# Attention of a transformer layer: exponentials one step behind their row maxima

## The chip, the core and the metric

The kernel runs on one core of a Trainium2 chip. A core has five engines that run their own instruction streams and meet through semaphores: PE (TensorE, matmuls and transposes into PSUM), ACT (ScalarE), DVE (VectorE), POOL (GpSimd) and SP (SyncE, which issues transfers here). What is measured is the device time of one execution in microseconds (us). The median of three runs before the change is 1681.77 us (1679.8 to 1682.81).

## What is computed

One layer over 32 batches of 256 tokens and 128 channels: causal attention with 16 heads, a residual with a layer norm, then a mixture of 8 experts (the best 2 per token), a residual and a layer norm.

```python
att = einsum('bhcq,bhCq->bhcC', q, k) / d_query      # q, k, v: projections of x, 64 per head
att = where(causal, att, -inf)
p = softmax(att, axis=-1)
y = einsum('bhcC,bhCv->bhcv', p, v)
x1 = layernorm(x + einsum('dvh,bhcv->bcd', W, y) * c)
logits = x1 @ Wg                                      # top 2 of 8 experts, softmax over the two
out = layernorm(x1 + sum over the two experts of gate * W2(silu(W1 x1) * (W3 x1)))
```

## The kernel before

There are three phases: attention with the routing (about the first 1200 us), the experts on gathered tokens, and a last sum with a layer norm. The change lies in the first alone.

The attention phase works on **pairs of heads**: 8 pairs per batch (NP), 32 batches, 256 pairs. One **step** k starts one pair; 16 steps (two batches) are a trip, and 16 trips run as one unrolled trip, a loop of 14, and one unrolled trip with a tail of 16 more steps that drains the pipeline. `hp` is the step's place in its batch (0 to 7); `at.pair(off)` is the pair of this step plus `off`. Each engine runs its own list of work per step, strictly in the order written out in its `step` function, so that the lags between engines are set by these offsets.

The path of pair n: PE projects q and k of it one step ahead (`project`, lines 720 to 722, into PSUM tile T), ACT copies them to `qk_sb` (`qk_copy`, line 447), PE makes the scores in S (`scores`, line 734), DVE adds the mask and takes row maxima in two halves, one per head (line 589, `nmax`), ACT takes exponentials of each half into `p_sb` with their row sums (`exps`, line 496), DVE inverts the sums (`invert`, line 546), POOL scales `p_sb` (`scale`, line 386), PE transposes it (`transpose_p`, line 745, tile PT), DVE copies that out (`copy_pT`, line 553), PE multiplies by the values (`values`, line 766, tile Y), ACT copies that to `yT_sb` (`y_copy`, line 468). PE mixes the heads of a batch (`mix`, line 775), DVE, POOL and PE make the normed row x1 of it, and the routing work follows.

Two buffers matter. S has two tiles, one for even and one for odd pairs: `scores` of pair n waits until the exponentials of pair n-2 are done (`p_ready` at 4(n-1)), since they read the same tile. T is a single tile: projections, value pieces (`v_chunk`, lines 783 to 785), the transposes of x1 (line 814), the logits (line 792) and the routing's prefix sums all go through it, each copied out by ACT before the next is written.

Order within a step before the change, for step n:

- PE: wait for `qk_copy` of n, auxiliary work through T if this step has some, scores(n), transposes(n-2), project(n+1), values(n-3), and mix at hp 3.
- ACT: y_copy(n-4), copy of the auxiliary work, exps(n, first half), qk_copy(n+1), exps(n, second half).
- DVE: invert(n-1, second half), residual at hp 4, maxima(n), copy_pT(n-2, 0), invert(n, 0), copy_pT(n-2, 1), then routing work.
- POOL: x1 at hp 5, scale(n), its routing work (`scatter`, line 375: 8 indirect transfers per trip, two in each of steps 12 to 15), `split` of the next input at hp 7, the variance at hp 4.

So the exponentials of a pair run in the same step as its maxima; `p_sb` has four buffers (PB).

Of the kernel before, what the change touches and what calls it, by code (L numbers as in the profile page):

```python
# [11 lines left out]
ACT = mybir.ActivationFunctionType  # L12
AX = mybir.AxisListType

P = 128
# [15 lines left out]
def attention_phase(nc, ctx, keep, xT, x, wq, wk, wv, wz, wg, w1, w3, w2, x1_dram, slot_list):  # L31
# [12 lines left out]
    GROUPS = 2 * (C // P) * 2  # L44
    H, HD = wz.shape[:2]
    NP = H // 2
    CHOOSE, GATES, ASSIGN, SCATTER = NP, NP + 2, NP + 3, NP + 4
    VC = 4
    V_AT = {1: 0, 2: 1, 4: 2, 5: 3}
    PB = 4  # L50
    TC = C // P
    TRIPS = NB // 2
# [274 lines left out]
    def _(pool):  # L327
# [49 lines left out]

        def scale(at):

            n = at.pair(0)  # L380
            j = at.par(0)
            p = p_sb[at.par(0, PB)][:].rearrange("p (h k) -> p h k", h=2)
            for h in range(2):
                wait_alone(pool, consts, (rinv_done, n * 2 + (h + 1)))
                for c, (o, w) in enumerate(PIECES):
                    last = nc.gpsimd.tensor_tensor(p[:, h, o:o + w], p[:, h, o:o + w], rinv[j][:, h, c:c + 1].to_broadcast([P, w]),  # L386
                                                   ALU.mult)
                last.then_inc(p_scaled, 1)
# [6 lines left out]
            nc.gpsimd.tensor_tensor(xT_lo[j][:], xT_raw[j][:], xT_hi[j][:].bitcast(F32), ALU.subtract).then_inc(xt_split, 1)  # L395

        def step(at):
            if at.hp == 5 and at.has_batch(-1):
                j = at.bpar(-1)
                b = at.batch(-1)  # L400

                if not (at.first and at.kb < 3):
                    wait(pool, x1_stored[j], at.i * 16 + ((at.kb - 1) // 2) * 16)
                    wait(pool, x1T_done, b - 1)
                pool.wait_ge(cen_done, b + 1)
                nc.gpsimd.tensor_tensor(x1_cur[j][:], x1_cen[j][:], rstd[j][:].unsqueeze(2).to_broadcast([P, TC, D]),
                                        ALU.mult).then_inc(x1_ready, 1)
            if at.has(0):
                scale(at)
            if at.first:  # L410
                split_piece(at.k)
            if at.has_route(CHOOSE):
                advance(at.trip())
            if at.k % (2 * NP) >= SCATTER and at.has_route(at.k % (2 * NP)):
                for g in range(2):
                    scatter(at.trip(), (at.k % (2 * NP) - SCATTER) * 2 + g)
            if at.hp == NP - 1 and at.has_batch(2):
                split(at.batch(2), at.bpar(2), (at.i + (at.kb + 2) // 2) * 16 + 16)

            if at.hp == 4 and at.has_batch(-1):  # L420
                j = at.bpar(-1)
                b = at.batch(-1)
                wait(pool, stats_done, b + 1)
                nc.gpsimd.tensor_tensor(veps[j][:], mv[j][:, :, 1], eps[:], ALU.add).then_inc(veps_done, 1)
                pool.wait_ge(veps_done, b + 1)
                nc.gpsimd.tensor_tensor(rstd[j][:], veps[j][:], neghalf[:], ALU.pow).then_inc(rstd_done, 1)
                pool.wait_ge(rstd_done, b + 1)
                nc.gpsimd.tensor_tensor(x1_cen[j][:], r_sb[j][:], mv[j][:, :, 0:1].to_broadcast([P, TC, D]),
                                        ALU.subtract).then_inc(cen_done, 1)
# [8 lines left out]
    def _(act):  # L438
# [23 lines left out]
        def y_copy(at, off):  # L462

            n = at.pair(off)
            act.wait_ge(y_done, n + 1)
            if at.hp == 4:
                wait(act, z_step, at.batch(0))
            nc.scalar.activation(y_sb[:, at.hp_of(off)], Y, ACT.Copy).then_inc(y_evac, 1)  # L468

        def aux_copy(at):  # L470

            if at.hp == 0 and at.has_batch(-2):
                b, jt = at.batch(-2), at.bpar(-2) * TC
                act.wait_ge(logits_done, b + 1)
                wait(act, onehot_ready, at.batch_trip(-2))
                nc.scalar.activation(lg[:, jt:jt + TC], T[:, 0:TC * E].rearrange("p (t e) -> p t e", e=E), ACT.Copy).then_inc(lg_ready, 1)
            if at.v_piece() is not None:
                v_copy(at.batch(0), at.bpar(0), at.v_piece())
            if at.has_route(ASSIGN):
                act.wait_ge(prefix_done, at.trip() + 1)  # L480
                wait(act, place_ready, at.trip())
                nc.scalar.activation(counts_sb[:], T[:, 0:(GROUPS + 1) * E], ACT.Copy).then_inc(prefix_evac, 1)
            if at.hp == NP - 1 and at.has_batch(-1):
                act.wait_ge(x1T_done, at.batch(0))
                wait(act, logits_done, at.batch(-1))
                nc.scalar.activation(x1T_sb[:], T[:, 0:C], ACT.Copy).then_inc(x1T_evac, 1)

        def exps(at, h):
            n = at.pair(0)
            j = at.par(0)  # L490
            if h == 0:
                wait(act, pT_done, (n - (PB - 1)) * 2)
                wait(act, rinv_done, (n - 1) * 2)
            act.wait_ge(max_done, n * 4 + (h * 2 + 2))
            for c, (o, w) in enumerate(PIECES):
                nc.scalar.activation(p_sb[at.par(0, PB)][:, h * PH + o:h * PH + o + w], S[j][:, h * BANK + o:h * BANK + o + w], ACT.Exp,  # L496
                                     bias=nmax[j][:, h, c:c + 1], scale=-1.0,
                                     accum_out=rsum[j][:, h, c:c + 1]).then_inc(p_ready, 1)

        def step(at):  # L500
            if at.has(-4):
                y_copy(at, -4)
            aux_copy(at)
            if at.has(0):
                exps(at, 0)
            if at.has(1):
                qk_copy(at, 1)
            if at.has(0):
                exps(at, 1)
            if at.has_route(GATES):  # L510
                act.wait_ge(gap_ready, at.trip() + 1)
                wait(act, entry_ready, at.trip())
                nc.scalar.activation(egap[:], gap[:], ACT.Exp).then_inc(egap_ready, 1)
# [17 lines left out]
    def _(dve):  # L531
# [23 lines left out]
        def residual(at):  # L555

            b, j = at.batch(-1), at.bpar(-1)
            dve.wait_ge(z_step, b + 1)
            if at.has(-4):
                dve.wait_ge(y_evac, at.pair(-3))  # L560
            dve.wait_ge(xr_landed[j], (at.i + (at.kb - 1) // 2) * 16 + 16)
            wait(dve, x1_ready, b - 1)
            nc.vector.tensor_tensor(r_sb[j][:], Z.rearrange("p (t d) -> p t d", t=TC), x_res[j][:], ALU.add).then_inc(r_ready, 1)
# [10 lines left out]
            last.then_inc(stats_done, 1)  # L574

        def step(at):
            if at.has(-1):
                invert(at, -1, 1)
            if at.hp == 4 and at.has_batch(-1):
                residual(at)  # L580
            if at.has(0):

# [3 lines left out]
                for h in range(2):  # L586
                    for c, (o, w) in enumerate(PIECES):
                        s_ap = S[j][:, h * BANK + o:h * BANK + o + w]
                        nc.vector.tensor_tensor_reduce(out=s_ap, in0=s_ap, in1=mask[:, 2 * P - w:], scale=1.0, scalar=3.0e38,  # L589
                                                       op0=ALU.add, op1=ALU.min, accum_out=nmax[j][:, h, c:c + 1]).then_inc(max_done, 1)  # L590
            if at.has(-2):
                copy_pT(at, -2, 0)
            if at.has(0):
                invert(at, 0, 0)
            if at.has(-2):
                copy_pT(at, -2, 1)
            if at.hp == 4 and at.has_batch(-1):
                moments(at)
            if at.has_route(CHOOSE):
                choose_first(at.trip())  # L600
            if at.has_route(CHOOSE + 1):
                choose_second(at.trip())
            if at.has_route(GATES):
                gates(at.trip())
            if at.has_route(ASSIGN):
                assign(at.trip())

        T4 = GROUPS // 2
# [101 lines left out]
    def _(pe):  # L710
# [76 lines left out]
        def aux(at):  # L787

            if at.hp == 0 and at.has_batch(-2):
                pe.wait_ge(x1T_evac, at.batch(-2) + 1)  # L790
                for t in range(TC):
                    last = nc.tensor.matmul(T[:, t * E:t * E + E], x1T_sb[:, t * P:t * P + P], wg_sb[:], start=True, stop=True)
                last.then_inc(logits_done, 1)
            if at.v_piece() is not None:
                v_chunk(at.batch(0), at.bpar(0), at.v_piece())
            if at.has_route(ASSIGN):
# [9 lines left out]
                    last = nc.tensor.matmul(after, ones_b[:], either_b[:, t:t + 1].to_broadcast([P, GROUPS - 2 * t - 1, E]),  # L806
                                            start=False, stop=(t == GROUPS // 2 - 1), skip_group_check=True)
                last.then_inc(prefix_done, 1)
            if at.hp == NP - 1 and at.has_batch(-1):
                pe.wait_ge(x1_ready, at.batch(0))  # L810
                wait(pe, lg_ready, at.batch(-1))
                j = at.bpar(-1)
                for t in range(TC):
                    last = nc.tensor.transpose(T[:, t * P:t * P + P], x1_cur[j][:, t], ident[:])
                last.then_inc(x1T_done, 1)

        def aux_gone(at):

            if at.hp == 0 and at.has_batch(-2):
                pe.wait_ge(lg_ready, at.batch(-2) + 1)  # L820
            if at.v_piece() is not None:
                pe.wait_ge(v_evac, at.batch(0) * VC + (at.v_piece() + 1))
            if at.has_route(ASSIGN):
                pe.wait_ge(prefix_evac, at.trip() + 1)
            if at.hp == NP - 1 and at.has_batch(-1):
                pe.wait_ge(x1T_evac, at.batch(0))

        def step(at):
            if at.has(0):
# [1 line left out]
            aux(at)  # L831
            if at.has(0):
                scores(at)
            if at.has(-2):
                transpose_p(at, -2)
            if at.has(1):
                aux_gone(at)
                project(at, 1)
            if at.has(-3):
                values(at, -3)  # L840
            if at.hp == 3 and at.has_batch(-1):
                mix(at)

        pe.wait_ge(consts, 9)
# [389 lines left out]
```

## Time and profile before

| | us |
|---|---|
| median of three runs | 1681.77 |
| the profiled execution | 1680.64 |
| its span, first to last instruction | 1678.9 |
| PE busy | 1500.8 (89%) |
| POOL busy | 1044.8 (62%) |
| ACT busy | 1013.7 (60%) |
| DVE busy | 949.8 (57%) |
| attention with routing | about 0 to 1203 |
| experts | about 1211 to 1600 |
| last sum and norm | about 1600 to 1679 |

A timeline row gives the start in us, the duration, engine, line, operation, tile written and read, and how many instructions were merged; in brackets stands the idle time before it and what ended it. A busy PE is not a PE at its peak, as the ends of matmuls are modelled: the distance from start to start of the same work in following steps tells more.

### The profile page before, as it was taken

Reading aid. Unit: us, or ns where it says so; the run is one execution under the profiler, and the core shown is the slowest. Engines: PE = TensorE matmul, PEld = TensorE weight load, DVE = VectorE, ACT = ScalarE, POOL = GpSimd, SP = SyncE. Lnnn points to the kernel's source line nnn. Section 1 sums busy time; section 2 is a strip of 40 time slices with the busy share of each in tenths; the row PEclk is TensorE's granted clock in tenths of the full one; section 3 lists DMA queues with packets and bytes.
Section 4 is the critical chain, followed back from the end, with each engine's and each line's share of the span. In section 5 each row is a group of like instructions: output and inputs, shape, how many; then the busy total and the mean of one; then the engine's idle time right before and its main releaser. Section 6 shows DMA issues by size and latency. Waiting matters only on the chain. (4 is left out here: it accounts for less than half of the span.)

```text
span 1678.9 us, 43450 instructions
## 1 busy us (share of the span) xinstructions
PE 1500.8 (89%) x11448; PEld 1218.8 (73%) x11448; DVE 949.8 (57%) x4025; ACT 1013.7 (60%) x3446; POOL 1044.8 (62%) x1672
## 2 busy tenths in 40 slices
PE   6999999999999999999999999999199999999930
PEld 4777777777777777777777777776188888888830
DVE  4666667667576766667566665756333333333327
ACT  5766666666566666666666665665056666666626
POOL 6856475665657666465665646566366666666637
PEclk9999999999999999999999999999689999999975
DMA  7100000000000000000000000000022241111134
GB/s 217 33 11 11 10 10 19 10 10 10 10 10 20 10 10 10 10 10 16 13 10 10 10 10 10 10 14 5 6 48 49 50 148 49 48 47 49 45 126 186
DMA packets 67620, 58.38 MB, mean 35 GB/s; under 512 B 30736, under 2 KB 56464, under 8 KB 67472
## 3 DMA queue, kind: packets, MB, share of 16 engines
q1 hardware_dynamic: 53136, 33.79, 7.1%
q0 software_dynamic: 13184, 18.85, 4.1%
q10 hardware_dynamic: 1152, 4.19, 0.6%
q14 instruction: 106, 0.87, 0.3%
q8 instruction: 42, 0.69, 0.2%
HBM read 38.49 MB, written 18.30 MB: 34 GB/s over the span
## 5 line engine op out<-in xcount | busy, mean ns | idle before, releaser
L386 POOL TENSOR_TENSOR p_sb<-p_sb,rinv 128x256 f32<-128x256 f32 (+1 forms) x1024 | 492.5, 506 | 402.2 <-DVE rinv L546 401.5
L496 ACT ACTIVATE p_sb<-psS,nmax 128x256 f32<-128x256 f32 (+1 forms) x1024 | 423.0, 424 | 306.1 <-DVE nmax L589 304.3
L589 DVE CUSTOM_DVE_ANT_0 psS<-psS,mask 128x256 f32<-128x256 f32 (+1 forms) x1024 | 336.1, 391 | 136.1 <-PE psS L734 130.9
L553 DVE COPY pT_sb<-psPT 128x384 f32<-128x384 f32 x512 | 283.9, 554 | 9.2 <-PE psPT L745 4.8
L734 PE MATMUL psS<-qk_sb 64*128 64x256 f32 (+1 forms) x2048 | 239.9, 353 | 13.5 <-ACT qk_sb L447 13.5
L734 PEld LDWEIGHTS psS<-qk_sb 64*128 64x128 f32 x2048 | 182.4, 188 | 87.7 <-issue 39.0
L745 PE MATMUL psPT<-ident,p_sb 128*128 128x128 f32 x1536 | 231.6, 286 | 6.3 <-POOL p_sb L386 6.0
L766 PE MATMUL psYZ<-pT_sb,v_sb 128*64 128x256 f32 (+1 forms) x2048 | 225.0, 341 | 0.5 <-ACT yT_sb L468 0.5
L496 ACT ACTIVATION_READ_ACCUMULATOR p_sb<-psS,nmax 128x1 f32 x1024 | 212.7, 208 | 0.0
L745 PEld LDWEIGHTS psPT<-ident,p_sb 128*128 128x128 f32 x1536 | 165.4, 142 | 42.4 <-issue 5.7
L946 POOL DMA_INDIRECT y<-y_sb,slots x136 | 133.5, 981 | 89.9 <-ACT y_sb L972 86.1
L766 PEld LDWEIGHTS psYZ<-pT_sb,v_sb 128*64 128x64 f32 x2048 | 125.1, 137 | 73.7 <-issue 2.8
L996 DVE TENSOR_TENSOR xg_lo<-psXT,xg_hi 128x128 fp32r<-128x128 f32 x136 | 39.7, 292 | 244.3 <-ACT xg_hi L962 244.3
L546 DVE RECIPROCAL rinv<-rsum 128x2 f32<-128x2 f32 x512 | 84.9, 166 | 143.4 <-ACT p_sb L496 85.5
L468 ACT ACTIVATE yT_sb<-psYZ 128x256 f32<-128x256 f32 x256 | 102.5, 401 | 95.8 <-PE psYZ L775 87.4
L940 POOL DMA_INDIRECT xg<-x,slots x136 | 130.7, 961 | 47.6 <-issue 42.7
L447 ACT ACTIVATE qk_sb<-psT 128x512 f32<-128x512 f32 x256 | 152.0, 594 | 9.1 <-PE psT L722 9.1
L375 POOL DMA_INDIRECT slot_list<-entry,slot_u x128 | 127.7, 997 | 39.4 <-issue 29.4
L589 DVE DVE_READ_ACCUMULATOR2_ANT nmax<- 128x1 f32 x1024 | 145.5, 142 | 0.0
L1040 PE MATMUL psYO<-f,hidT_sb 128*128 x1088 | 143.8, 275 | 1.5 <-ACT hidT_sb L977 1.5
L1040 PEld LDWEIGHTS psYO<-f,hidT_sb 128*128 128x128 f32 x1088 | 132.1, 192 | 14.5 <-issue 1.9
L775 PE MATMUL psYZ<-wz_sb,yT_sb 128*128 128x128 f32 x1024 | 122.8, 279 | 0.5 <-ACT yT_sb L468 0.5
(140 smaller groups left out, 2715.8 us busy)
## 6 DMA issues: line engine op xcount, KB each, us to landing
xT_raw<-in_xT SPq DMA_DIRECT2D x32, 128.0 KB, 2.2
x_res<-in_x SPq DMA_DIRECT2D x32, 128.0 KB, 2.3
w_raw<-in_w SPq DMA_DIRECT2D x16, 256.0 KB, 5.7
x<-x_cur SPq DMA_DIRECT2D x32, 128.0 KB, 1.9
x_all<-x SPq DMA_DIRECT2D x4, 1024.0 KB, 10.9
ya<-y SPq DMA_DIRECT2D x8, 512.0 KB, 5.0
yb<-y SPq DMA_DIRECT2D x8, 512.0 KB, 5.9
out<-o ACTq DMA_DIRECT2D x8, 512.0 KB, 2.7
```

The costliest lines, as they stand in the source:

```text
L375: nc.gpsimd.indirect_dma_start(out=slot_list, out_offset=bass.IndirectOffsetOnAxis(ap=slot_u[:, g:g + 1], axis=0), in_=entry[:, g], in_off ...
L386: last = nc.gpsimd.tensor_tensor(p[:, h, o:o + w], p[:, h, o:o + w], rinv[j][:, h, c:c + 1].to_broadcast([P, w]), ALU.mult)
L447: nc.scalar.activation(qk_sb[at.par(off)][:], T[:], ACT.Copy).then_inc(qk_ready, 1)
L496: nc.scalar.activation(p_sb[at.par(0, PB)][:, h * PH + o:h * PH + o + w], S[j][:, h * BANK + o:h * BANK + o + w], ACT.Exp, bias=nmax[j][:, ...
L553: nc.vector.tensor_copy(pT_sb[at.par(off)][:, h * PH:h * PH + PH], PT[:, h * BANK:h * BANK + PH]).then_inc(pT_evac, 1)
L589: nc.vector.tensor_tensor_reduce(out=s_ap, in0=s_ap, in1=mask[:, 2 * P - w:], scale=1.0, scalar=3.0e38, op0=ALU.add, op1=ALU.min, accum_ou ...
L734: last = nc.tensor.matmul(S[j][:, h * BANK + o:h * BANK + o + w], qk_sb[j][rows, q0:q0 + P], qk_sb[j][rows, C:C + w], start=True, stop=True)
L745: last = nc.tensor.transpose(PT[:, h * BANK + oT:h * BANK + oT + P], p[:, h * PH + o:h * PH + o + P], ident[:])
L766: last = nc.tensor.matmul(Y[h * HD:h * HD + HD, t * P:C], v_sb[jb][:, t, cols], keys, start=(t == 0), stop=(t == TC - 1))
L940: nc.gpsimd.indirect_dma_start(out=xg[t % XR][:], out_offset=None, in_=x1.rearrange("b c d -> (b c) d"), in_offset=bass.IndirectOffsetOnAx ...
L946: nc.gpsimd.indirect_dma_start(out=y, out_offset=bass.IndirectOffsetOnAxis(ap=entry[:, t, 1:2], axis=0), in_=y_sb[t % YR][:], in_offset=No ...
L1040: last = nc.tensor.matmul(YO[:, 0:D], hidT_sb[t % 2][:, a * P:a * P + P], w[:, a * D:a * D + D], start=(a == 0), stop=(a == A - 1))
```

## The change

Exponentials of pair n-1 run in step n, one step behind their maxima, and all that hangs on them moves by one step: `scale`, `invert`, the transposes (lag three), `copy_pT`, the values (lag four), `y_copy` (lag five), `mix` (hp 4), residual, variance and x1. The value pieces go to hp 2, 3, 5, 6 and the transposes of x1 from hp 7 to hp 0, the logits to hp 1. The routing begins one step later; its gates are made together with the places; its 8 scatters go into three steps (13, 14, 15) as 3, 3 and 2 where they went into four as 2 each. `scores`, `project`, `qk_copy`, the maxima, and the buffers are as before.

```diff
@@ attention_phase
-    CHOOSE, GATES, ASSIGN, SCATTER = NP, NP + 2, NP + 3, NP + 4
+    CHOOSE, ASSIGN, SCATTER = NP + 1, NP + 4, NP + 5
-    V_AT = {1: 0, 2: 1, 4: 2, 5: 3}
+    V_AT = {2: 0, 3: 1, 5: 2, 6: 3}
+    SCATTERS = [(0, 3), (3, 6), (6, 8)]
@@ gpsimd: scale
-            n = at.pair(0)
-            j = at.par(0)
-            p = p_sb[at.par(0, PB)][:].rearrange("p (h k) -> p h k", h=2)
+            n = at.pair(-1)
+            j = at.par(-1)
+            p = p_sb[at.par(-1, PB)][:].rearrange("p (h k) -> p h k", h=2)
@@ gpsimd: step
-            if at.hp == 5 and at.has_batch(-1):
+            if at.hp == 6 and at.has_batch(-1):
...
-            if at.has(0):
+            if at.has(-1):
                 scale(at)
...
-            if at.has_route(CHOOSE):
+            if at.has_route(CHOOSE + 1):
                 advance(at.trip())
             if at.k % (2 * NP) >= SCATTER and at.has_route(at.k % (2 * NP)):
-                for g in range(2):
-                    scatter(at.trip(), (at.k % (2 * NP) - SCATTER) * 2 + g)
+                for g in range(*SCATTERS[at.k % (2 * NP) - SCATTER]):
+                    scatter(at.trip(), g)
...
-            if at.hp == 4 and at.has_batch(-1):
+            if at.hp == 5 and at.has_batch(-1):
@@ scalar: y_copy, aux_copy
-            if at.hp == 4:
+            if at.hp == 5:
                 wait(act, z_step, at.batch(0))
...
             if at.hp == 0 and at.has_batch(-2):
+                act.wait_ge(x1T_done, at.batch(-1))
+                wait(act, logits_done, at.batch(-2))
+                nc.scalar.activation(x1T_sb[:], T[:, 0:C], ACT.Copy).then_inc(x1T_evac, 1)
+            if at.hp == 1 and at.has_batch(-2):
...
-            if at.hp == NP - 1 and at.has_batch(-1):
-                act.wait_ge(x1T_done, at.batch(0))
-                wait(act, logits_done, at.batch(-1))
-                nc.scalar.activation(x1T_sb[:], T[:, 0:C], ACT.Copy).then_inc(x1T_evac, 1)
@@ scalar: exps, step
-            n = at.pair(0)
-            j = at.par(0)
+            n = at.pair(-1)
+            j = at.par(-1)
...
-                nc.scalar.activation(p_sb[at.par(0, PB)][:, h * PH + o:h * PH + o + w], S[j][:, h * BANK + o:h * BANK + o + w], ACT.Exp,
+                nc.scalar.activation(p_sb[at.par(-1, PB)][:, h * PH + o:h * PH + o + w], S[j][:, h * BANK + o:h * BANK + o + w], ACT.Exp,
...
-            if at.has(-4):
-                y_copy(at, -4)
+            if at.has(-5):
+                y_copy(at, -5)
             aux_copy(at)
-            if at.has(0):
+            if at.has(-1):
                 exps(at, 0)
             if at.has(1):
                 qk_copy(at, 1)
-            if at.has(0):
+            if at.has(-1):
                 exps(at, 1)
-            if at.has_route(GATES):
+            if at.has_route(CHOOSE + 2):
...
@@ vector: residual, step
-            if at.has(-4):
-                dve.wait_ge(y_evac, at.pair(-3))
+            if at.has(-5):
+                dve.wait_ge(y_evac, at.pair(-4))
...
-            if at.has(-1):
-                invert(at, -1, 1)
-            if at.hp == 4 and at.has_batch(-1):
+            if at.has(-2):
+                invert(at, -2, 1)
+            if at.hp == 5 and at.has_batch(-1):
                 residual(at)
...
-            if at.has(-2):
-                copy_pT(at, -2, 0)
-            if at.has(0):
-                invert(at, 0, 0)
-            if at.has(-2):
-                copy_pT(at, -2, 1)
-            if at.hp == 4 and at.has_batch(-1):
+            if at.has(-3):
+                copy_pT(at, -3, 0)
+            if at.has(-1):
+                invert(at, -1, 0)
+            if at.has(-3):
+                copy_pT(at, -3, 1)
+            if at.hp == 5 and at.has_batch(-1):
                 moments(at)
...
-            if at.has_route(GATES):
+            if at.has_route(ASSIGN):
                 gates(at.trip())
-            if at.has_route(ASSIGN):
                 assign(at.trip())
@@ tensor: aux, aux_gone
             if at.hp == 0 and at.has_batch(-2):
-                pe.wait_ge(x1T_evac, at.batch(-2) + 1)
+                pe.wait_ge(x1_ready, at.batch(-1))
+                wait(pe, lg_ready, at.batch(-2))
+                j = at.bpar(-2)
+                for t in range(TC):
+                    last = nc.tensor.transpose(T[:, t * P:t * P + P], x1_cur[j][:, t], ident[:])
+                last.then_inc(x1T_done, 1)
+            if at.hp == 1 and at.has_batch(-2):
+                pe.wait_ge(x1T_evac, at.batch(-1))
...
-            if at.hp == NP - 1 and at.has_batch(-1):
-                pe.wait_ge(x1_ready, at.batch(0))
...
@@ tensor: step
-            if at.has(-2):
-                transpose_p(at, -2)
+            if at.has(-3):
+                transpose_p(at, -3)
             if at.has(1):
                 aux_gone(at)
                 project(at, 1)
-            if at.has(-3):
-                values(at, -3)
-            if at.hp == 3 and at.has_batch(-1):
+            if at.has(-4):
+                values(at, -4)
+            if at.hp == 4 and at.has_batch(-1):
                 mix(at)
```

## Rows read from the trace of the kernel before

**Rows 1.** the page's part 1: busy us (share of the span), instructions

```profile
PE 1500.8 (89%) x11448; PEld 1218.8 (73%) x11448; DVE 949.8 (57%) x4025; ACT 1013.7 (60%) x3446; POOL 1044.8 (62%) x1672
```

**Rows 2.** waits, 81 to 1096 us: engine, line, releaser: total us, times, longest

```profile
ACT p_sb L496 <- DVE nmax L589: 271.7, 223, 4.0
```

**Rows 3.** timeline of PE, 589.5 to 625 us

```profile
589.73 0.92 PE L734 MATMUL psS<-qk_sb 64*128 64x256 f32 x8
...
593.02 0.50 PE L783 MATMUL psT<-wv_hi,xT_hi 128*128 128x512 f32 x1
...
593.91 0.92 PE L734 MATMUL psS<-qk_sb 64*128 64x256 f32 x8
...
596.08 0.28 PE L722 MATMUL psT<-xT_hi,wk_lo 128*128 128x256 f32 x1
596.29 0.87 PE L766 MATMUL psYZ<-pT_sb,v_sb 128*64 128x256 f32 x8
597.39 0.92 PE L734 MATMUL psS<-qk_sb 64*128 64x256 f32 x8 [0.24 <-ACT qk_sb L447]
...
605.03 0.92 PE L734 MATMUL psS<-qk_sb 64*128 64x256 f32 x8
...
624.37 0.81 PE L734 MATMUL psS<-qk_sb 64*128 64x256 f32 x6
```

**Rows 4.** timeline of all engines, 593 to 598 us: DVE and ACT

```profile
594.98 0.43 DVE L589 CUSTOM_DVE_ANT_0 psS<-psS,mask 128x256 f32<-128x256 f32 x1 [1.01 <-PE psS L734]
...
595.75 0.47 ACT L496 ACTIVATE p_sb<-psS,nmax 128x256 f32<-128x256 f32 x1 [1.14 <-DVE nmax L589]
...
596.56 0.59 ACT L447 ACTIVATE qk_sb<-psT 128x512 f32<-128x512 f32 x1
...
597.04 0.48 ACT L496 ACTIVATE p_sb<-psS,nmax 128x256 f32<-128x256 f32 x1
...
597.73 0.22 ACT L496 ACTIVATION_READ_ACCUMULATOR p_sb<-psS,nmax 128x1 f32 x1
```

**Rows 5.** timelines of PE at two trip starts and in one trip's end

```profile
151.49 0.92 PE L734 MATMUL psS<-qk_sb 64*128 64x256 f32 x8
...
643.99 0.92 PE L734 MATMUL psS<-qk_sb 64*128 64x256 f32 x8
...
1096.17 0.92 PE L734 MATMUL psS<-qk_sb 64*128 64x256 f32 x8
```

**Rows 6.** timelines of DVE and PE at one loop end

```profile
658.66 0.17 DVE L546 RECIPROCAL rinv<-rsum 128x2 f32<-128x2 f32 x1 [3.99 <-issue]
...
661.13 0.50 PE L783 MATMUL psT<-wv_hi,xT_hi 128*128 128x512 f32 x1 [2.46 <-ACT qk_sb L447]
```

**Rows 7.** timeline of PE, 443 to 450 us

```profile
445.00 1.31 PE L734 MATMUL psS<-qk_sb 64*128 64x256 f32 x8
...
448.65 0.36 PE L722 MATMUL psT<-xT_hi,wk_lo 128*128 128x256 f32 x1
```

**Rows 8.** timeline of ACT, 444 to 450 us

```profile
449.04 0.60 ACT L447 ACTIVATE qk_sb<-psT 128x512 f32<-128x512 f32 x1 [0.91 <-PE psT L722]
```

**Rows 9.** timeline of POOL, 643 to 672 us

```profile
645.50 1.04 POOL L375 DMA_INDIRECT slot_list<-entry,slot_u  x1 [0.17 <-issue]
646.84 0.97 POOL L375 DMA_INDIRECT slot_list<-entry,slot_u  x1 [0.30 <-issue]
...
650.24 1.90 POOL L386 TENSOR_TENSOR p_sb<-p_sb,rinv 128x256 f32<-128x256 f32 x4
652.31 1.04 POOL L375 DMA_INDIRECT slot_list<-entry,slot_u  x1 [0.17 <-issue]
```

**Rows 10.** timeline of PE, 1150 to 1184 us: the tail

```profile
1164.11 0.92 PE L734 MATMUL psS<-qk_sb 64*128 64x256 f32 x8
...
1177.73 3.84 PE L775 MATMUL psYZ<-wz_sb,yT_sb 128*128 128x128 f32 x32 [0.48 <-ACT yT_sb L468]
```

**Rows 11.** windows: stretch, length, busy PE, PEld, DVE, ACT, POOL, granted clock, DMA, GB/s

```profile
445.00:448.90 3.90, 3.90 (x21) 3.44 (x20) 2.49 (x12) 1.64 (x6) 3.71 (x7) 0.56 0.02 1
```

More of the change, by code:

```diff
@@ L808, in aux @@
                 last.then_inc(prefix_done, 1)
-            if at.hp == NP - 1 and at.has_batch(-1):
-                pe.wait_ge(x1_ready, at.batch(0))
[L811 to L815, printed above, removed]
         def aux_gone(at):
             if at.hp == 0 and at.has_batch(-2):
-                pe.wait_ge(lg_ready, at.batch(-2) + 1)
+                pe.wait_ge(x1T_evac, at.batch(-1))
+            if at.hp == 1 and at.has_batch(-2):
+                pe.wait_ge(lg_ready, at.batch(-1))
             if at.v_piece() is not None:
@@ L824, in aux_gone @@
                 pe.wait_ge(prefix_evac, at.trip() + 1)
-            if at.hp == NP - 1 and at.has_batch(-1):
-                pe.wait_ge(x1T_evac, at.batch(0))
         def step(at):
```

## Prediction

> **What bounds the kernel now.** I read the page's busy shares first: PE is busy for 89% of the span [rows 1], and the change touches only the attention phase, so I went to the longest waits there. The longest that this change addresses is ACT's, 271.7 us for `nmax` [rows 2]. It alone says nothing, since ACT is not the engine with the most work; whether it sets the pace is read from PE. In PE's timeline I took the distance from scores to scores over the eight intervals of one batch [rows 3]: with a value piece ahead of the scores 4.18 us (589.73 to 593.91), a plain step 3.48 (593.91 to 597.39), the mix with a value piece 7.64 (597.39 to 605.03), and the five others together 19.34 (605.03 to 624.37: two more value pieces, one plain step, so 7.50 for the step with the transposes of x1 and the one with the logits). A batch is 34.64 us. In a plain step PE has 0.24 us idle ahead of the scores, ended by `qk_sb` [rows 3]. The chain behind that wait is one loop through three engines [rows 4]: scores at 593.91, maxima from 594.98, first half of the exponentials from 595.75, `qk_copy` from 596.56 to 597.15, scores again at 597.39. So ACT's wait for `nmax` is on the path, because `qk_copy` stands behind the first half in ACT's list. The gap on PE is small because PE has about 3.2 us of work of its own in such a step.
>
> The trip is more than two batches. From 151.49 to 1096.17 there are 13 trips [rows 5], 72.67 us each, against 2 x 34.64 = 69.28: 3.4 us are lost per trip, at the loop's end. There DVE resumes 3.99 us late with nothing to wait for ("issue"), and PE idles 2.46 us [rows 6].
>
> **The change part by part.** *The exponentials.* `exps` of pair n-1 no longer wait for maxima of the same step, so `qk_copy` of pair n+1 starts when the projection is done. From the plain step: last projection matmul 596.08 + 0.28 = 596.36 [rows 3]; ACT takes it over 0.03 later where it waits for just that (448.65 + 0.36 = 449.01, copy at 449.04) [rows 7, 8]. That is 2.48 us behind the scores where it is 2.65 now (596.56 - 593.91): 0.17 earlier. Were this all, each of these steps would gain 0.17.
>
> But the exponentials are also what frees S. `scores` of pair n+1 wait for all four `p_ready` of pair n-1, and this wait is not changed. Today those are a full step old. After the change the second half of pair n-1 is the last thing ACT does in step n, behind `qk_copy` of n+1. So the wait on `p_ready` becomes the one that ends last: 2.48, then 0.48 from the start of `qk_copy` to the next exponential (596.56 to 597.04), then 0.91 until its second sum is read out (597.04 to 597.73 + 0.22) [rows 4]: 3.87. The hand-over to PE lies between 0.03 [rows 7, 8] and the 0.24 that the scores now take from the end of `qk_copy` [rows 3, 4]; three waits stand in a row there and here one is left behind the last, so I take 0.10: **3.97 us** for a plain step, bounds 3.90 and 4.11. Queued behind this wait on PE are transposes(n-3), project(n+2) and values(n-4), so everything of the next step shifts with it; ACT itself has slack, since behind the second half it has only a y copy and the first half of the next pair before the next projection is done.
>
> *Steps with auxiliary work.* A value piece fills PE between `qk_copy` and the scores (593.02 to 593.91, 0.89) [rows 3], so it covers the new wait: 4.18 - 0.17 = 4.01, just above 3.97. The transposes of x1 and the logits take less, now 7.50 together, 7.16 without the maxima; they don't cover it, so each becomes 3.97. The mix step stays 7.64, as PE works through it without a gap. A batch after: three value pieces 12.03, mix 7.64, four others 15.88, sum 35.55 against 34.64: +0.91, over the 31 batches that have all of this **+28 us** (bounds: with 3.90, 35.27 and +20; with 4.11, which then also holds the value pieces, 36.41 and +55).
>
> *Scatters and the loop's end.* The same 8 scatters now start a step later and in three steps. POOL needs 1.34 us for one (645.50 to 646.84), 2.07 for scaling a pair (650.24 to 652.31), and about 2.4 for variance and x1 in between (646.84 + 0.97 to 650.24, rounded up) [rows 9]; today the first starts 1.5 after the scores of step 13 (643.99) [rows 5, 9], after the change 1.5 after those of step 14. Count from there: three scatters end at 5.5, variance and x1 at 7.9, pair 13 scaled at 10.0, three scatters 14.0, pair 14 scaled 16.0, two scatters 18.7, the split of the input (below 0.8, from the gap that it fills) and pair 15 at 21.3. PE reaches the transposes of pair 14 in step 17, at 3 x 3.97 + about 1.2 for the second half = 13.1: 2.9 late; in the next step it is ready for pair 15 at about 20.0 and waits until 21.3. Sum **4.2 us per trip**. The late DVE is hidden in that: its inverse comes about 3.5 into step 16, at 11.5, and POOL turns to pair 14 at 14.0. So the 3.4 lost per trip today are exchanged for 4.2: +0.8 x 14 = **+11 us**. Bounds: all of it hidden, -47 (the first rival); with 1 us more or less of POOL time in the burst, -3 to +25.
>
> *The tail.* In the last trip pair 15 is scaled behind all 8 scatters, today behind 6, and the burst starts a step less a bit earlier against it: 2 x 1.34 + 3.1 = 5.8 later. The last mix waits for just that today (scores 1164.11, mix 1177.73, 13.6 later) [rows 10]. **+6 us** (0 to 6, if the drained steps absorb it).
>
> *Costed at nothing:* the routing on DVE moved by a step (it lies in steps where DVE then has over 1 us of idle time, and gates and places fall into the mix step, in which DVE waits anyway; without that cover about 1 us per trip); SP's queue, whose store of x1 and two loads wait for x1 and so go out a step later (the loads are used most of a batch later; without cover 2.2 us per batch); the start, where the first exponentials come a step later but no later than their scores (below 4 us once).
>
> *A rule weighed against the trace.* At one loop end PE had idled over 2 us, and behind it the granted clock was 0.56 for 3.9 us, which is half of its 2.4 GHz for most of it [rows 11]; from the scores to the last projection matmul went 3.65 us (445.00 to 448.65) [rows 7], against 2.17 at full clock [rows 3]: 1.48 more. With 0.24 us of idle time in a plain step the rows show no such fall [rows 3]. The Trainium skill, page "TensorE: Matmul & The Clock Gate", section "A second HAM failure mode: psum-queue depth-cycling", says that short idle times of PE between groups of matmuls, repeated each iteration, can make the clock go back and forth between its levels. By the rows at 0.24 us the sum needs no such term; by that rule the 0.9 us of idle time in each step after the change would bring one, which is the third rival.
>
> *Sum.* 28 + 11 + 6 = 45 us on the profiled execution's 1680.64 (span 1678.9 and 1.74 around it): 1725.6. It lies 1.1 below the median of the three runs, so about 1726.
>
> **The rivals.** *The loop's end heals (faster).* Exponentials and `qk_copy` no longer hang on the maxima, so DVE's late start after the branch [rows 6] costs PE nothing. If POOL's burst also reached the transposes in time, all 14 x 3.4 = 47 us come back: 1680.6 + 28 + 6 - 47 = 1667. It decides at a burst of about 4 us less than the 21.3 counted above. For it: the lag of two steps between exponentials and transposes, each step longer by 0.5. Against it: the spacing of the scatters, which today already fills POOL without a gap from 645.50 on [rows 9].
>
> *The change does only what it says.* If the second half's exponentials were not awaited, plain steps are 3.31, x1 and logits 7.16, a batch 33.45, so -37, with +11 and +6: 1661. Against it stands the order in ACT's list and the wait in `scores`; I see no way for it.
>
> *The clock falls (slower still).* PE idles 0.9 us in most steps and in the burst more at once. If that costs one step per batch at the lower clock, 31 x 1.48 = 46 more: 1772. It decides where a stretch of idle time as short as one of these brings the clock down; the fall that rows show stood behind more than 2 us.
>
> **How the numbers follow.** The forecast has 0.75, the first rival 0.07, the second 0.03, the clock 0.15. The predicted time is 1726; the forecast's own range is 1700 (bounds of the steps and of POOL both low) to 1755. To leave out no more than 2 in 10 it goes from 1697 to 1775, which takes in most of the clock's case. A measurement of this kernel tells 0.2% (3.4 us) from no change; faster than that are the two first rivals, 0.10; a mixture of a healed loop end and longer steps could fall within it, 0.02; slower has 0.88.
>
> **What would show it.** Right: the plain step about 3.97 from scores to scores, with PE's idle time ahead of them ended by ACT's `p_sb` at line 496 and no longer by `qk_sb`; ACT's wait for `nmax` nearly gone, and in its place a wait of ACT's `qk_sb` for PE's `psT`; steps with a value piece near 4.01, the mix step at 7.64; behind step 16 waits of PE's transposes for POOL's `p_sb`, over 1 us each, and the idle time ahead of the value piece there gone. Wrong: plain steps at 3.3, which would mean that the second half is not awaited; trips of 71 us, which would mean that POOL's burst is absorbed; or granted clocks well below 1.00 between the loop ends.

## The result and the profile after

The changed kernel takes 1718.73 us in the median of four runs (1717.12 to 1720.77), against 1681.44 before: a ratio of 1.0209 [1.0174, 1.0244]. It is slower, by 37 us, and the interval is clear of 1. The profiled execution is at 1717.12 with a span of 1715.4, 36.5 more than before. The prediction was 1726, with a range that holds the result. Its sum is nevertheless 8.5 us too high (45 against 36.5), and one of its three terms missed.

The page of the changed kernel: part 1, then three groups of part 5 (busy us, mean ns | idle time before them, and what ended most of it). The lines of ACT, DVE and POOL stand one higher than before.

```profile
PE 1504.2 (88%) x11448; PEld 1216.8 (71%) x11448; DVE 916.5 (53%) x4025; ACT 1017.5 (59%) x3446; POOL 1047.0 (61%) x1672
...
L497 ACT ACTIVATE p_sb<-psS,nmax 128x256 f32<-128x256 f32 (+1 forms) x1024 | 422.1, 425 | 0.1
L448 ACT ACTIVATE qk_sb<-psT 128x512 f32<-128x512 f32 x256 | 152.9, 597 | 327.4 <-PE psT L722 327.4
...
L734 PE MATMUL psS<-qk_sb 64*128 64x256 f32 (+1 forms) x2048 | 237.9, 351 | 54.2 <-ACT p_sb L497 48.2
```

PE has the same work as before [rows 1]. ACT's wait for `nmax` [rows 2] is gone, as the change says, with 0.1 us left ahead of the exponentials. In its place ACT waits for the projection, and PE stands still ahead of the scores for ACT's exponentials, where it stood 0.24 us for `qk_sb` [rows 3]. The waits of the changed kernel, from 81 to 1120 us (total us, times, longest), show the same and one thing more, the transposes' wait for POOL:

```profile
ACT qk_sb L448 <- PE psT L722: 288.1, 225, 4.1
...
PE psS L734 <- ACT p_sb L497: 40.0, 71, 0.7
...
PE psPT L745 <- POOL p_sb L387: 24.4, 42, 1.1
```

The timeline of PE in the changed kernel: a plain step, which answers to [rows 3], one loop end, which answers to [rows 5, 6], and the tail [rows 10]:

```profile
591.97 0.92 PE L734 MATMUL psS<-qk_sb 64*128 64x256 f32 x8
...
594.14 0.28 PE L722 MATMUL psT<-xT_hi,wk_lo 128*128 128x256 f32 x1
...
595.91 0.92 PE L734 MATMUL psS<-qk_sb 64*128 64x256 f32 x8 [0.69 <-ACT p_sb L497]
...
145.28 0.92 PE L734 MATMUL psS<-qk_sb 64*128 64x256 f32 x8
...
153.00 0.44 PE L794 MATMUL psT<-ident,x_cur 128*128 128x128 f32 x2 [0.54 <-POOL x_cur L407]
153.36 0.92 PE L734 MATMUL psS<-qk_sb 64*128 64x256 f32 x8
...
157.53 0.92 PE L734 MATMUL psS<-qk_sb 64*128 64x256 f32 x8
...
159.54 0.55 PE L745 MATMUL psPT<-ident,p_sb 128*128 128x128 f32 x3 [1.09 <-POOL p_sb L387]
160.47 0.55 PE L745 MATMUL psPT<-ident,p_sb 128*128 128x128 f32 x3 [0.38 <-POOL p_sb L387]
...
163.39 0.92 PE L734 MATMUL psS<-qk_sb 64*128 64x256 f32 x8
...
164.59 0.55 PE L745 MATMUL psPT<-ident,p_sb 128*128 128x128 f32 x3 [0.28 <-POOL p_sb L387]
165.53 0.55 PE L745 MATMUL psPT<-ident,p_sb 128*128 128x128 f32 x3 [0.39 <-POOL p_sb L387]
...
168.40 0.92 PE L734 MATMUL psS<-qk_sb 64*128 64x256 f32 x8
...
1193.12 0.92 PE L734 MATMUL psS<-qk_sb 64*128 64x256 f32 x8 [0.74 <-ACT p_sb L497]
...
1213.54 4.99 PE L775 MATMUL psYZ<-wz_sb,yT_sb 128*128 128x128 f32 x32 [0.48 <-ACT yT_sb L469]
```

The timeline of ACT in the same plain step, which answers to [rows 4]:

```profile
594.45 0.60 ACT L448 ACTIVATE qk_sb<-psT 128x512 f32<-128x512 f32 x1 [0.97 <-PE psT L722]
594.95 0.47 ACT L497 ACTIVATE p_sb<-psS,nmax 128x256 f32<-128x256 f32 x1
...
595.65 0.21 ACT L497 ACTIVATION_READ_ACCUMULATOR p_sb<-psS,nmax 128x1 f32 x1
```

Lay the two timelines over each other: the scores start at 591.97; the projection is through and `qk_copy` starts 2.48 later, at 594.45; the second half of the exponentials starts 0.50 behind it and its last sum is read out at 595.65 + 0.21 = 595.86; PE starts the next scores at 595.91. The step is 3.94 us long, where it was 3.48, and PE stands still for 0.69 of it.

Where the 36.5 us lie: from scores to scores a batch of the changed kernel is 4 x 3.93 or 3.94, 3 x 4.07 or 4.06, and 7.64, together 35.58 against 34.64. For 31 batches that is 29.1 (0.94 each). The last scores come at 1193.12 instead of 1164.11 [rows 10], 29.0 later, so nothing was gained or lost at the loop's ends on balance: the 13 trips from 153.36 to 1122.68 take 74.56 each, 3.4 more than two batches, and 3.4 were lost before. (In the kernel before 0.5 of these 3.4 is a lower clock: in 5 of its 13 trips the second step takes 4.9 to 6.3 instead of 4.19, at a granted clock of 0.61 to 0.81 where it was read.) The last mix comes 20.4 behind the last scores where it came 13.6 behind them (+6.8), and 0.7 lie behind the mix's start (the mix itself takes 4.99 where it took 3.84).

### The profile page after: what moved, and what is told of

It is laid out like the page before. It is cut to its first block and busy times, and to the rows that moved or that the text cites. A ratio compares the mean times of both kernels' runs of the same rounds, so it can differ in the third digit from the quotient of the medians.

```text
span 1715.4 us, 43492 instructions
## 1 busy us (share of the span) xinstructions
PE 1504.2 (88%) x11448; PEld 1216.8 (71%) x11448; DVE 916.5 (53%) x4025; ACT 1017.5 (59%) x3446; POOL 1047.0 (61%) x1672
## 3 DMA queue, kind: packets, MB, share of 16 engines
q10 hardware_dynamic: 1152, 4.19, 0.6%
## 5 line engine op out<-in xcount | busy, mean ns | idle before, releaser
L554 DVE COPY pT_sb<-psPT 128x384 f32<-128x384 f32 x512 | 276.8, 546 | 16.8 <-PE psPT L745 16.7
L734 PEld LDWEIGHTS psS<-qk_sb 64*128 64x128 f32 x2048 | 178.0, 187 | 134.6 <-ACT p_sb L497 98.0
L745 PE MATMUL psPT<-ident,p_sb 128*128 128x128 f32 x1536 | 235.6, 286 | 29.8 <-POOL p_sb L387 29.4
L766 PE MATMUL psYZ<-pT_sb,v_sb 128*64 128x256 f32 (+1 forms) x2048 | 229.1, 346 | 0.5 <-ACT yT_sb L469 0.5
L497 ACT ACTIVATION_READ_ACCUMULATOR p_sb<-psS,nmax 128x1 f32 x1024 | 217.3, 212 | 0.0
```

The lines of the kernel that those rows point to most:

```text
L497: nc.scalar.activation(p_sb[at.par(-1, PB)][:, h * PH + o:h * PH + o + w], S[j][:, h * BANK + o:h * BANK + o + w], ACT.Exp, bias=nmax[j][: ...
L554: nc.vector.tensor_copy(pT_sb[at.par(off)][:, h * PH:h * PH + PH], PT[:, h * BANK:h * BANK + PH]).then_inc(pT_evac, 1)
L734: last = nc.tensor.matmul(S[j][:, h * BANK + o:h * BANK + o + w], qk_sb[j][rows, q0:q0 + P], qk_sb[j][rows, C:C + w], start=True, stop=True)
L745: last = nc.tensor.transpose(PT[:, h * BANK + oT:h * BANK + oT + P], p[:, h * PH + o:h * PH + o + P], ident[:])
L766: last = nc.tensor.matmul(Y[h * HD:h * HD + HD, t * P:C], v_sb[jb][:, t, cols], keys, start=(t == 0), stop=(t == TC - 1))
```

## Experiments

Four kernels start from the changed kernel (e1 to e4), three from the kernel before (e5 to e7). All ratios are to the kernel before.

**e1: both halves of the exponentials ahead of `qk_copy`.** The theory: the scores wait because the half that frees S stands behind `qk_copy` in ACT's list. The rival: it is the lag of a step as such, or POOL, that makes the steps longer.

```diff
@@ scalar: step
             if at.has(-1):
                 exps(at, 0)
+                exps(at, 1)
             if at.has(1):
                 qk_copy(at, 1)
-            if at.has(-1):
-                exps(at, 1)
```

> The changed kernel with one edit: ACT does both halves of the exponentials of pair n-1 ahead of the copy of q and k of pair n+1, where the changed kernel has the copy between the halves. Theory (the S tile is freed late, because the second half stands behind that copy): the wait of the scores for the exponentials goes, the plain step falls from 3.94 to about 3.3, a step with a value piece stays near 4.0, the mix step at 7.64; POOL's burst at the loop's end then has less time to hide in, so a trip of 71.9 us where the changed kernel has 74.6. Time about 1680. Rival (the longer steps come from the moved auxiliary work, the longer lags or PE's clock): plain steps stay at 3.9 and the time near 1717.

Measured: 1677.58 us (1671.69 to 1678.33), ratio 0.9958 [0.9934, 0.9981]. Plain steps 3.32, the mix 7.64, steps with a value piece 4.07. PE's own waits of e1, 81 to 1120 us (a third, of 2.5 us, comes once):

```profile
PE psPT L744 <- POOL p_sb L387: 27.6, 44, 1.3
PE psT L793 <- POOL x_cur L407: 14.0, 13, 1.1
```

The wait of the scores for `p_sb` has gone altogether, and a plain step is 0.62 shorter than in the changed kernel. So the lag doesn't make the steps longer; the place of the second half in ACT's list does. What is left to lose is at the loop's end: the steps there are 4.69, 3.94, 6.05 and 5.01 in 7 of 13 trips (in the other 6 the third takes 7.35 to 7.54 and the fourth is at its 4.07), and a trip is 72.20 where two of its batches make 67.7. That is POOL, on which PE now waits for `p_sb` and `x_cur`.

**e2: the scatters spread.** One scatter in each of steps 13 to 15 and of the first five steps of the next trip, nothing else.

```diff
@@ gpsimd: step
-            if at.k % (2 * NP) >= SCATTER and at.has_route(at.k % (2 * NP)):
-                for g in range(*SCATTERS[at.k % (2 * NP) - SCATTER]):
-                    scatter(at.trip(), g)
+            for g in range(GROUPS):
+                later, place_in = divmod(SCATTER + g, 2 * NP)
+                if at.k % (2 * NP) == place_in:
+                    t = at.i + (at.k // (2 * NP) - 1 - later)
+                    if not isinstance(t, int) or 0 <= t < TRIPS:
+                        scatter(t, g)
```

(POOL's second trip is unrolled as well, as its scatters belong to the trip before.)

> The changed kernel with one edit: POOL issues its 8 scatters of a trip one per step, in steps 13 to 15 and in the first five of the next trip, where the changed kernel has 3, 3 and 2 in steps 13 to 15 (POOL's second trip is unrolled for that). Theory (POOL's burst sets the loss at the loop's end of the changed kernel and hides DVE's late start): the waits of the transposes for p_sb go, about 0.8 us per trip is left for DVE's late start, a trip is 71.9 us instead of 74.6; with a shorter tail the time is about 1672. Rival (DVE's late start sets that loss, as in the kernel before): a trip stays near 74.5, and only the tail gets shorter, about 1710.

Measured: 1663.11 us (1659.47 to 1664.07), ratio 0.9882 [0.9835, 0.9929]. The plain steps stay at 3.93, but all trips of the loop are 71.18 or 71.19, which is two batches of 35.58 and nothing more. PE has a single wait of its own between 81 and 1120 us in e2:

```profile
PE psS L745 <- ACT p_sb L508: 44.7, 88, 0.7
```

So POOL's burst of scatters was the whole of the loop's end in the changed kernel, and the last mix now comes 12.3 behind the last scores instead of 20.4. DVE's late start after the branch doesn't reach PE: the 0.8 us per trip that was expected for it, and with it the 71.9 and 1672, did not come.

**e3: e1 and e2 together.**

> Both edits of the two kernels above on the changed kernel. Theory: they add, as they mend two places; plain step 3.3, trip 68.4 us, time about 1617, below the kernel before. Rival (the steps can't become shorter than about 3.5, or the loop's end keeps its loss whatever POOL does): trip of 71 us or more, time about 1665.

Measured: 1606.12 us (1603.94 to 1606.53), ratio 0.9538 [0.9492, 0.9584]. Trips of 67.73, plain steps 3.32. Part 1 of the page of e3:

```profile
PE 1478.4 (92%) x11448; PEld 1212.8 (76%) x11448; DVE 898.8 (56%) x4025; ACT 1045.0 (65%) x3446; POOL 1042.5 (65%) x1672
```

Against the changed kernel e1 gains 41 us, e2 56, and both together 113. That is 16 more than the sum, since e1 alone gave part of its gain back at the loop's end (4.5 us lost per trip, 72.20 against 67.7, where the changed kernel loses 3.4). It is faster than both kernels, 4.6% under the one before and 6.6% under the changed one. The trips hold two batches and nothing more; the expected 68.4 had the same 0.8 us for DVE in it as that of e2.

**e4: `qk_copy` ahead of both halves.** The suspected cost doubled: the first half of the exponentials stands behind `qk_copy` as well.

```diff
@@ scalar: step
-            if at.has(-1):
-                exps(at, 0)
             if at.has(1):
                 qk_copy(at, 1)
             if at.has(-1):
+                exps(at, 0)
                 exps(at, 1)
```

> The changed kernel with one edit: the copy of q and k stands ahead of both halves of the exponentials of pair n-1 in ACT's list, so that two halves instead of one lie between it and the next scores. Theory (scores wait for the last exponential, which waits for that copy): every step but the mix step becomes about 0.8 us longer than the plain step of the changed kernel, 4.75 us, the steps with a value piece too; the loop's end hides more of POOL's burst, so a trip of 82 us, time about 1840. Rival (the exponentials are not on the path of PE): steps stay near 3.95 and the time near 1717.

Measured: 1852.82 us (1850.35 to 1855.29), ratio 1.1007 [1.0937, 1.1077]. All steps but the mix and those next to the loop's end are 4.74, 0.80 above the changed kernel's plain step: about the time of one half of the exponentials. PE's waits of e4, 81 to 1120 us:

```profile
PE psS L733 <- ACT p_sb L497: 165.6, 175, 1.5
```

The wait grew from 40 us to 166, and it now holds the value pieces' steps too. The time is 13 us over the expected 1840, as a trip takes 82.8 and not 82. Together with e1 that settles the first term of the prediction.

**e5: the scatters spread in the kernel before.** The same edit as in e2, with the scatters in steps 12 to 15 and the first four of the next trip. It asks whether the loss at the loop's end of the kernel before was POOL's as well.

> The kernel before with one edit: its 8 scatters go one per step, into steps 12 to 15 and the first four of the next trip. Theory (in the kernel before the loop's end loses time because DVE resumes late and the copy of q and k hangs on its maxima, with POOL's burst hidden behind that): trips stay near 72.5 us, and only the tail gets shorter, by up to 9 us; time about 1672. Rival (POOL's burst sets the loss there already, as in the changed kernel): trips fall by about 2.5 us to 70, time about 1640.

Measured: 1658.35 us (1655.17 to 1659.55), ratio 0.9852 [0.9821, 0.9883]. Trips of 71.46, 1.2 shorter than before, between the two expectations; the last mix comes 8.8 behind the last scores instead of 13.6. PE's wait at the loop's end [rows 6] is still there, for a reason that the timelines of DVE and PE in e5 show:

```profile
581.66 0.17 DVE L557 RECIPROCAL rinv<-rsum 128x2 f32<-128x2 f32 x1 [3.13 <-issue]
...
584.13 0.50 PE L794 MATMUL psT<-wv_hi,xT_hi 128*128 128x512 f32 x1 [2.00 <-ACT qk_sb L458]
```

DVE still starts late after the branch, and in the order of the kernel before ACT's list hangs on DVE's maxima. But it starts less late: the idle time at this place is 2.54 to 3.46 us, 2.89 in the mean, against 2.83 to 4.17 and 3.61 before. The first step of a trip is 0.7 shorter by it (5.98 in the mean instead of 6.72). Another 0.4 of the 1.2 comes from the clock, which is low in the second step of 2 trips of 13 instead of 5.

**e6: the kernel before with its scatters as 3, 3 and 2.** The change's grouping of the scatters alone.

```diff
@@ attention_phase
-    CHOOSE, GATES, ASSIGN, SCATTER = NP, NP + 2, NP + 3, NP + 4
+    CHOOSE, GATES, ASSIGN, SCATTER = NP, NP + 2, NP + 3, NP + 5
+    SCATTERS = [(0, 3), (3, 6), (6, 8)]
@@ gpsimd: step
-                for g in range(2):
-                    scatter(at.trip(), (at.k % (2 * NP) - SCATTER) * 2 + g)
+                for g in range(*SCATTERS[at.k % (2 * NP) - SCATTER]):
+                    scatter(at.trip(), g)
```

> The kernel before with the change's grouping of the scatters alone: none in step 12, then 3, 3 and 2 in steps 13 to 15. Theory (DVE's late start hides a POOL burst of this size in the kernel before, so the grouping costs nothing as long as the exponentials wait for the maxima): trips within 0.5 us of the kernel before, time 1681 to 1690, with the tail 0 to 3 us longer. Rival (the grouping itself costs the loop's end its 3 us): trips longer by 2 us or more, time above 1705.

Measured: 1703.62 us (1700.73 to 1711.69), ratio 1.014 [1.0097, 1.0183]: just under what the rival wanted and well over the theory. Trips of 74.14, 1.5 longer than before. The timelines of DVE and PE at one loop end of e6:

```profile
526.32 0.17 DVE L547 RECIPROCAL rinv<-rsum 128x2 f32<-128x2 f32 x1 [4.74 <-issue]
...
528.79 0.80 PE L784 MATMUL psT<-wv_hi,xT_hi 128*128 128x512 f32 x1 [3.60 <-ACT qk_sb L448]
...
530.37 1.65 PE L735 MATMUL psS<-qk_sb 64*128 64x256 f32 x8
```

DVE starts later still (3.57 to 4.74, mean 4.09), PE idles longer, and behind it PE runs at a lower clock: the scores take 1.65 instead of 0.92. From 530.37 to 536.20 the granted clock is 0.68. In 10 of 13 trips the step behind the loop's end is 5.6 to 6.3 long instead of 4.19, in the kernel before in 5; that is about half of the 1.5. So the grouping by three would have cost the kernel before 1.4%. What it costs in the changed kernel, apart from the burst as a whole that e2 takes out, no run shows.

**e7: the kernel before with its scatters away from the loop's end,** two in each of steps 2 to 5 of the next trip. If the scatters near the branch lengthen DVE's late start, it must shorten further. (POOL's second trip is unrolled as in e2. Of the kernel before the expectation left out one trip, with 2.83 us.)

```diff
@@ gpsimd: step
-                for g in range(2):
-                    scatter(at.trip(), (at.k % (2 * NP) - SCATTER) * 2 + g)
+                later, place_in = divmod(2 * NP + 2 + g // 2, 2 * NP)
+                if at.k % (2 * NP) == place_in:
...
+                        scatter(t, g)
```

> The kernel before with one edit: its 8 scatters go, two per step, into steps 2 to 5 of the next trip, so that none lies near the loop's end. In the kernels so far DVE resumes behind the loop's end after 3.3 to 4.2 us of idle time with scatters two per step around it (kernel before), 3.6 to 4.7 with three per step, and 2.5 to 3.5 with one per step. Theory (the scatters lengthen DVE's late start at the loop's end): its idle time there falls to 2.5 us or less in most trips, the step into hp 1 of the first batch to about 5.3 us, a trip to about 70.5 us; time about 1645. Rival (the late start has its own length, and the differences so far come from when DVE reaches the loop's end): idle time of 2.5 to 3.5 us as with one per step, trips of 71.5 us, time about 1658.

Measured: 1666.68 us (1664.34 to 1667.31), ratio 0.9864 [0.9814, 0.9914]. The idle time of DVE at the branch is 2.54 to 2.81, 2.62 in the mean, just above the theory's bound, and the step next to it is 5.53 to 5.81 long, where the theory had 5.3. The trip came out at 72.07 and not at 70.5, mainly because two later steps, those into places 1 and 2 of the second batch, grew from 4.19 and 4.26 to 4.49 and 4.84. The first held a wait of the transposes for `p_sb` of 0.2, as POOL was late from the scatters in their new place. For the second, the timelines of DVE, ACT and PE in e7:

```profile
552.09 1.05 DVE L633 TENSOR_TENSOR eq<-lg,top 128x32 f32<-128x32 f32 x1
...
555.38 0.47 ACT L507 ACTIVATE p_sb<-psS,nmax 128x256 f32<-128x256 f32 x1 [1.70 <-DVE nmax L600]
...
556.84 0.50 PE L794 MATMUL psT<-wv_hi,xT_hi 128*128 128x512 f32 x1 [0.69 <-ACT qk_sb L458]
557.22 0.19 DVE L633 TENSOR_TENSOR eq<-lg,top 128x32 f32<-128x32 f32 x1
```

A routing operation of DVE takes 1.05 us in this step of every trip of the loop, where it takes 0.19 in the next step, and in both steps of e5 and of the kernel before. The maxima behind it come later, `qk_copy` hangs on them, and PE waits 0.69. Why the operation takes longer there is open. The answer of e7 is in part only: fewer scatters nearby shorten the late start, but 2.5 us of it remain without any. The rival's second half is out: in e5 to e7 and in the kernel before DVE's idle time begins 0.36 or 0.37 ahead of the scores of a trip's first step, so the kernels differ in when DVE resumes and not in when it stops.

## Why the prediction was right, and which step of it failed

**The exponentials: right, in mechanism and in size.** The chain was put together from three durations of the kernel before: 2.48 to `qk_copy`, 0.48 to the second half, 0.91 for it. Measured: 2.48, 0.50 and 0.91. The hand-over was taken as 0.10 between 0.03 and 0.24 and is 0.05; a step is 3.94 and not 3.97. So the cheap hand-over holds; that the 0.24 of [rows 3] comes from three waits in a row is not shown by any run. e1 and e4 show the cause: the second half behind `qk_copy`.

**The value pieces: a little off.** 4.07 instead of 4.01. The 0.17 by which `qk_copy` starts earlier didn't pass through in full. The same 4.07 stands in e1, e2 and e3, where ACT's order and POOL's load differ, so it isn't the new wait that sets it. The x1 transposes and the logits are 3.93 as plain steps are, and the mix is 7.64. That both errors cancel is luck: a batch of 35.58 for 35.55, and 29.1 us for 28.

**"Scatters and the loop's end": this term failed.** It gave 4.2 us per trip against 3.4 before, +11 us in all; measured are 3.4 against 3.4, so about nothing. Transposes that wait for POOL came as said, if not "over 1 us each": only the first of four is. DVE's late start hides behind the burst, as said; in e2, without the burst, it doesn't reach PE either. What was mis-sized is the burst and the wait for it. The timeline of POOL in the changed kernel, from the scores of step 14 at 145.28:

```profile
146.74 1.09 POOL L376 DMA_INDIRECT slot_list<-entry,slot_u  x1 [0.18 <-issue]
...
150.41 0.21 POOL L425 TENSOR_TENSOR veps<-mv,eps 128x2 f32<-128x2 f32 x1
...
152.82 1.90 POOL L387 TENSOR_TENSOR p_sb<-p_sb,rinv 128x256 f32<-128x256 f32 x4
154.90 1.04 POOL L376 DMA_INDIRECT slot_list<-entry,slot_u  x1 [0.17 <-issue]
...
158.52 1.90 POOL L387 TENSOR_TENSOR p_sb<-p_sb,rinv 128x256 f32<-128x256 f32 x4
160.58 1.00 POOL L376 DMA_INDIRECT slot_list<-entry,slot_u  x1 [0.16 <-issue]
...
162.88 0.74 POOL L396 TENSOR_TENSOR xT_lo<-xT_raw,xT_hi 128x256 fp32r<-128x256 f32 x1
163.58 4.70 POOL L387 TENSOR_TENSOR p_sb<-p_sb,rinv 128x256 f32<-128x256 f32 x10
```

| from the scores of step 14 to | counted | measured |
|---|---|---|
| first three scatters done | 5.5 | 5.1 |
| variance and x1 done | 7.9 | 7.5 |
| pair 13 scaled, next scatter | 10.0 | 9.6 |
| three more scatters done | 14.0 | 13.2 |
| pair 14 scaled, next scatter | 16.0 | 15.3 |
| last two scatters done | 18.7 | 17.6 |
| split and pair 15 done | 21.3 | 163.58 + 1.90 - 145.28 = 20.2 |

I took 1.34 for every scatter, the distance from one to the next. The last of a row has no other behind it and costs its own 0.98; the gap to what follows was in the row for scaling already. Three rows of scatters give 3 x 0.36 = 1.1 us too many, and that is the difference in the last line. The second error is on the other side of the wait. I let the transposes wait until the whole pair was scaled (16.0). But they start with the first half, at 159.54, which is 14.3 behind 145.28, so PE stands for 1.09 + 0.38 and not for 2.9, and in the next step for 0.28 + 0.39 and not for 1.3. In 8 of the 13 trips the steps at the loop's end are longer by 0.24, 1.78, 0.95 and 0.15 (the last is the wait for `x_cur` at 153.00, which I had not counted): 3.1 together. In the other 5 a lower clock at the same place makes it 3.6 (74.76 a trip), as the windows below show, and the last trip of the loop loses 1.4 more as it is left. The lower bound given for this term, with 1 us less of POOL time in the burst, was -3, and holds what came.

**The tail: near, and for the reason given.** +6.8 to the last mix, +6 said, and 0.7 more behind it. POOL scales pair 15 from 13.5 behind the last scores where it did from 7.4: 6.1 later, with 5.8 counted. The rest goes with a lower clock: over the last values and the mix the granted clock is 0.68 (1211.51 to 1218.53), before it was 1.00 (1176.38 to 1181.57).

**The rivals.** The loop's end did not heal by itself, but its mechanism is real: with the burst spread it gives 1663 (e2), and 1667 was the price put on it. That the two are so near is partly luck: the price holds a tail 6 longer, and the tail of e2 is 1.3 shorter than before. That the change might do only what it says had plain steps of 3.31; e1, in which the wait is taken out of the path, has 3.32 (but 1678 and not 1661, as a batch is 33.85 and not 33.45 and the loop's end loses 4.5). The lower-clock rival put PE's idle time in a plain step at 0.9; from the prediction's own 3.97 and about 3.2 of work it would be about 0.75, and it is 0.69. The clock did not fall between the loop's ends: in all 13 trips the plain steps there are 3.93 or 3.94. The windows of the changed kernel (stretch, length, busy PE, PEld, DVE, ACT, POOL, granted clock, DMA share, GB/s): a stretch of 60 us, then the first long step at one of the 5 loop ends with a lower clock.

```profile
589.70:650.00 60.30, 54.97 (x441) 42.34 (x440) 36.86 (x180) 38.30 (x146) 38.83 (x71) 1.00 0.06 14
455.08:462.43 7.35, 5.88 (x32) 4.08 (x32) 3.96 (x20) 2.93 (x12) 6.82 (x11) 0.77 0.02 1
```

In the first stretch every plain step has up to 0.7 us of idle time on PE, and one loop end lies in it as well; the granted clock is 1.00, its 2.4 GHz. The rule of the Trainium skill (page "TensorE: Matmul & The Clock Gate", section "A second HAM failure mode: psum-queue depth-cycling") that short idle times of PE, frequent enough, make the clock go back and forth is not borne out by these steps; the measurement decides. In the second stretch the idle time was the same as at 159.54 (1.09 and 0.37), and yet this step is 7.35 long at a granted clock of 0.77, and that one 5.86 at 1.00 (157.53 to 163.39). What decides between these two is open.

## What to carry to other kernels

When work is moved a step later, ask what buffer its end sets free and who waits for that: a wait that was a step old can become the one that ends last, though nobody touched it, and then its place in its engine's list is what counts. Here two lines the other way round turn a loss of 2.1% into a gain of 0.4%, and with the burst spread into one of 4.6%. Count a burst on an engine off the path by where its pieces end, not by their distance from each other, and let a consumer that works in halves start with the first half.

## What the runs showed of the hardware

**DVE's late start at the loop's end depends on what POOL issues nearby.** In the order of the kernel before, its idle time there, ended by nothing that the profile shows in most trips, is 4.09 us in the mean of 13 trips with three scatters in a step (e6), 3.61 with two (before), 2.89 with one (e5) and 2.62 with none near (e7). In e5 and e7 POOL's second trip is unrolled as well. The direction is clear; by which way an indirect transfer of POOL holds up DVE there, no run shows.

**The same idle time brings the clock down in some trips and not in others.** In the changed kernel 5 of 13 loop ends show steps of 7.1 to 7.4 us, at a granted clock of 0.76 or 0.77, where the others have 5.85, with the same waits of PE in them (1.09 and 0.37).
